# Start-up of a fused transformer kernel: another order for the first tile pair, a folded weight matrix from split halves, another order in a grouped attention

## What was changed

Four parts. The start-up: the product of `Wq` and `Wk` is done from float32r halves in three products, and the bias terms are formed by two rounds of four matmuls of 32 output rows each, which lie beside each other in the array, and then gathered by short products after `a2(0)`. The first body: it has an order of its own (`body_first`), in which the cross-attention of tiles 0 and 1 is laid into itself and the weight halves are made alongside. `a2(1)` goes to another bank, the value product of tile 0 too, and half of the value product of tile 1 stands in front of the state products of tile 0. Every body: VectorE's rotary step waits for the q and the k products one by one. The grouped attention: another order on TensorE, ScalarE and VectorE.

```diff
@@ TensorE
             pe.wait_ge(s["vecs_in"], 16)
+            mqk_bank = (psTb, psB0, psB1, psB2)
             for k in range(DK):
-                pe.wait_ge(s[f"wqk_in{k}"], 32)
+                pe.wait_ge(s["qk_hi"], 2 * k + 2)
                 for it in range(DK):
-                    last = nc.tensor.matmul([psTb, psB0, psB1, psB2][it], Wq[:, k, it * P:(it + 1) * P], Wk[:, k, :],
-                                            start=(k == 0), stop=(k == DK - 1))
+                    nc.tensor.matmul(mqk_bank[it], WqHi[:, k, it * P:(it + 1) * P], WkHi[:, k, :], start=(k == 0), stop=False)
+                pe.wait_ge(s["qk_lo"], 2 * k + 2)
+                for it in range(DK):
+                    c = slice(it * P, (it + 1) * P)
+                    nc.tensor.matmul(mqk_bank[it], WqHi[:, k, c], WkLo[:, k, :], start=False, stop=False)
+                    last = nc.tensor.matmul(mqk_bank[it], WqLo[:, k, c], WkHi[:, k, :], start=False, stop=(k == DK - 1))
                     if k == DK - 1:
                         last.then_inc(s["p_m"], 1)
...
+            def row_parts(dst, bias_col, w):
+
+                for k in range(DK):
+                    last = nc.tensor.matmul(dst[HD * k:HD * k + HD, :], vec[:, bias_col + k:bias_col + k + 1].broadcast_to([P, HD]),
+                                            w[:, k, :], start=True, stop=True)
+                last.then_inc(s["p_vec"], 1)
+
             pe.wait_ge(s["consts_in"], 16)
             a1(0)
-            for it in range(DK):
-                for k in range(DK):
-                    nc.tensor.matmul(psA1[:, it:it + 1], Wk[:, k, it * P:(it + 1) * P], vec[:, V_BQ + k:V_BQ + k + 1],
-                                     start=(k == 0), stop=(k == DK - 1))
-            pe.wait_ge(s["p_prod"], 1)
-            for k in range(DK):
-                last = nc.tensor.matmul(psA1[:, 4:5], ones, prod[:, k:k + 1], start=(k == 0), stop=(k == DK - 1))
-            last.then_inc(s["p_vec"], 1)
-
-            def u_row():
-
-                for k in range(DK):
-                    last = nc.tensor.matmul(psM, vec[:, V_BK + k:V_BK + k + 1].broadcast_to([P, P]), Wq[:, k, :],
-                                            start=(k == 0), stop=(k == DK - 1))
-                last.then_inc(s["p_vec"], 1)
+            row_parts(psM, V_BQ, Wk), row_parts(psA1, V_BK, Wq)
+
+            def fold_vectors():
+
+                pe.wait_ge(s["p_prod"], 1)
+                pe.wait_ge(s["p_vece"], 1)
+                for it in range(DK):
+                    nc.tensor.matmul(psM[:, it:it + 1], cb_rows[:, it * P:(it + 1) * P], quarter[:, :], start=True, stop=True)
+                nc.tensor.matmul(psM[:, 4:5], ones, bqbk_part[:, :], start=True, stop=True).then_inc(s["p_vec"], 1)
+                pe.wait_ge(s["p_vece"], 2)
+                nc.tensor.matmul(psTb, quarter.broadcast_to([P, P]), u_rows, start=True, stop=True).then_inc(s["p_vec"], 1)
...
-            def body(i, first=False, last=False):
-
-                b1(i)
-                if first:
-                    pe.wait_ge(s["w_lo"], 3 * DK)
-                    pe.wait_ge(s["filled"], 4)
-                    pe.wait_ge(s["p_me"], DK + 1)
-                else:
-                    b6(i - 1)
-                b2qk(i), a3(i + 1)
+            def body(i, last=False):
+
+                b1(i), b6(i - 1), b2qk(i), a3(i + 1)
                 last or a1(i + 2)
                 b2v_begin(i), a4(i + 1), b2v_end(i), a5(i + 1), b3(i), a6(i + 1)
...
+            def body_first():
+
+                a3(1)
+                pe.wait_ge(s["wv_in"], 16)
+                a7_first(range(2)), a4(1), a7_first(range(2, DK)), a5(1, range(3)), b1(0), a5(1, range(3, DK)), a1(2)
+                pe.wait_ge(s["b_t1e"], 1)
+                pe.wait_ge(s["w_lo"], DK)
+                qkv(0, range(2))
+                pe.wait_ge(s["a_t1e"], 3)
+                a6(1), qkv(0, range(2, DK)).then_inc(s["b_qk"], 1)
+                pe.wait_ge(s["w_lo"], 2 * DK)
+                qkv(1).then_inc(s["b_qk"], 1)
+                pe.wait_ge(s["w_lo"], 3 * DK)
+                b2v_begin(0), b2v_end(0), a2(2, range(1))
+                pe.wait_ge(s["w_lo"], 4 * DK)
+                a7_part(1, range(2))
+                pe.wait_ge(s["filled"], 4)
+                pe.wait_ge(s["p_me"], DK + 1)
+                b3(0), a2(2, range(1, 2)), b4(0), a7_part(1, range(2, DK)), b5(0), a2(2, range(2, DK))
+                pe.wait_ge(s["w_lo"], 5 * DK)
 
             pe.wait_ge(s["p_me"], DK)
-            a2(0), u_row()
-            pe.wait_ge(s["p_vece"], 1)
-            a3(0), a1(1), a4(0)
-            pe.wait_ge(s["wv_in"], 16)
-            a5(0), a6(0), a7(0, first=True), a2(1)
-            body(0, first=True)
+            a2(0), fold_vectors()
+            a3(0), a1(1), a2(1, range(2), psB0), a4(0), a2(1, range(2, 3), psB0), a5(0), a2(1, range(3, DK), psB0), a6(0)
+            body_first()
...
-            prob_t(0), prob_t(1), weighted(0), prob_t(2), weighted(1), prob_t(3), weighted_t(0), weighted(2)
+            prob_t(0), prob_t(1), weighted(0), weighted(1), prob_t(2), weighted_t(0), prob_t(3), weighted(2)
             weighted_t(1), weighted(3), weighted_t(2), weighted_t(3)
@@ ScalarE
+            for k in range(DK):
+                act.wait_ge(s[f"wqk_in{k}"], 32)
+                copy(WqHi[:, k, :], Wq[:, k, :], "qk_hi")
+                copy(WkHi[:, k, :], Wk[:, k, :], "qk_hi")
...
             a1(1), a3(0), a4(0)
+            a5(0), a2(1, psB0), a6(0, first=True)
             act.wait_ge(s["wqkv_in"], 16)
-            weights(0, 4), a5(0), a6(0, first=True), weights(4, 12)
+            weights(0, 7), a3(1), weights(7, 10), a4(1), weights(10, 12)
             for k in range(DK):
                 copy(WvHi[:, k, :], WvT[:, k, :], "w_hi")
-
-            def body(i, first=False, last=False):
+            b1(0), a5(1), a1(2), a6(1), b2(0), b2v(0), b3(0)
+            act.wait_ge(s["wloop_in"], 32)
+            for k in range(DK):
+                copy(WoutHi[:, k, :], Wout[:, k, :], "w_hi")
+            b5(0), a2(2)
...
-            values(1), values(0), exps(0), values(3), exps(1), values(2), prob_t(0), exps(2), prob_t(1), exps(3)
-            prob_t(2), rows(0, (0, 1)), prob_t(3), rows(1, (0, 1)), outs(0)
+            values(1), values(0), exps(0), values(3), exps(1), values(2), prob_t(0), prob_t(1), exps(2), exps(3)
+            rows(0, (0, 1)), prob_t(2), rows(1, (1,)), outs(0), prob_t(3)
@@ VectorE
             def b_turn(n):
 
-                wait(dve, "b_qk", n + 1)
...
                 for w in range(2):
+                    wait(dve, "b_qk", 2 * n + w + 1)
...
+            for k in range(DK):
+                for i, (lo, w, hi) in enumerate(((WqLo, Wq, WqHi), (WkLo, Wk, WkHi))):
+                    dve.wait_ge(s["qk_hi"], 2 * k + i + 1)
+                    v.tensor_tensor(lo[:, k, :], w[:, k, :], hi[:, k, :].bitcast(F32), ALU.subtract).then_inc(s["qk_lo"], 1)
...
-            weights(0, 9), a_out(0), b_norm(0), weights(9, 12)
+            weights(0, 7), a_score(1), weights(7, 8), a_rsum(1), weights(8, 10), a_out(0), b_norm(0), a_norm(2)
...
+            b_low(0), weights(10, 12)
+            for k in range(DK):
+                dve.wait_ge(s["w_hi"], 3 * DK + k + 1)
+                v.tensor_tensor(WvLo[:, k, :], WvT[:, k, :], WvHi[:, k, :].bitcast(F32), ALU.subtract).then_inc(s["w_lo"], 1)
+            a_low(1), b_turn(0), b_rope(0), b_feat(0), a_rowc(2), b_state(0)
+            for k in range(DK):
+                dve.wait_ge(s["w_hi"], 4 * DK + k + 1)
+                v.tensor_tensor(WoutLo[:, k, :], Wout[:, k, :], WoutHi[:, k, :].bitcast(F32), ALU.subtract).then_inc(s["w_lo"], 1)
+            b_div(0), a_out(1), b_norm(1, lin=0)
...
-            scaled(0), scaled(1), normalised(0), scaled(2), normalised(1), scaled(3), normalised(2), normalised(3)
-            outs(0), rows(2), outs(1), rows(3), outs(2), outs(3)
+            scaled(0), scaled(1), normalised(0), normalised(1), scaled(2), scaled(3), normalised(2), normalised(3)
+            rows(1), outs(0), rows(2), outs(1), rows(3), outs(2), outs(3)
```

More of the change, by code:

```diff
@@ L148, in build @@
         qT = qbuf[:, 0:4096].rearrange("p (b c) -> p b c", b=B)
+        WqHi, WqLo = over("WqHi", "late", 0, [DK, D]), over("WqLo", "late", 2048, [DK, D])
+        WkHi, WkLo = over("WkHi", "late", 4096, [DK, D]), over("WkLo", "wloop", 0, [DK, D])
         WvHi = over("WvHi", "qbuf", 0, [DK, D])
@@ L201, in build @@
         ve2, rstd2, mhalf2 = small("ve2", 2), small("rstd2", 2), small("mhalf2", 2)
-        cbs, bqbk, prod = small("cbs", 4), small("bqbk", 1), small("prod", 4)
+        cbs, bqbk, vectors = small("cbs", 4), small("bqbk", 1), small("vectors", 6)
         btmp, beta = small("btmp", 1), small("beta", 1)
+        prod, bqbk_part, quarter = (vectors[:, lo:hi] for lo, hi in ((0, 4), (4, 5), (5, 6)))
+        cb_rows, u_rows = (kvb[:, :, :, :].rearrange("p b g c -> p (b g c)")[:, i * D:(i + 1) * D] for i in range(2))
```

(87 more changed lines are left out.)

20 lines of the change are left out of this document (7 added, 13 removed).

## The program it belongs to

```python
x = x + xattn(layernorm(x), ctx, ctx, phi, phi, phi, ...)   # changed: its start-up and first tiles
x = x + attn(layernorm(x), W_qkv, W_out)                    # changed: its first tile
x = x + ffn(layernorm(x), ...)                              # changed: one order in its attention

def xattn(q_in, k_in, v_in, phi_risk, phi_prio, phi_impl, Wq, bq, Wk, bk, Wv, bv, ...):
    Q, K, V = q_in @ Wq.T + bq, k_in @ Wk.T + bk, v_in @ Wv.T + bv
    att = einsum('bsd,btd->bst', Q, K) * d ** -0.5 + beta_risk * phi_risk + beta_prio * phi_prio - beta_impl * phi_impl
    return einsum('bst,btd->bsd', softmax(att), V)

def attn(x, W_qkv, W_out):                                  # linear attention, 16 heads of 32
    q, k, v = heads(x @ W_qkv)
    q, k = elu(rope(q) * SCALE) + 1.0, elu(rope(k)) + 1.0
    kv, k_sum = einsum('bhtd,bhtv->bhdv', k, v), k.sum(axis=2)
    return (einsum('bhtd,bhdv->bhtv', q, kv) / maximum(q . k_sum, 1e-6)) @ W_out
```

## The kernel as it stood

| | before |
|---|---|
| median of 3 runs | 690.6 us (687.62 to 690.6) |
| profiled execution | 689.97 us, span 688.2 us |
| TensorE busy | 649.9 us (94%) |
| TensorE weight loads | 505.3 us (73%) |
| VectorE busy | 426.0 us (62%) |
| ScalarE busy | 284.4 us (41%) |
| GpSimd busy | 112.0 us (16%) |
| DMA | 138.40 MB, mean 201 GB/s |

### One profiled run, no edit

The page is one execution under the profiler, slowest core; times in us unless marked ns, Lnnn a source line. Parts: engine busy times, 40 slices in busy tenths (PEclk is TensorE's granted clock), DMA queues, the critical chain, the costliest instruction groups (busy, mean ns, idle before and its releaser), DMA issues.

```text
span 688.2 us, 11414 instructions
## 1 busy us (share of the span) xinstructions
PE 649.9 (94%) x4083; PEld 505.3 (73%) x4083; DVE 426.0 (62%) x1038; ACT 284.4 (41%) x686; POOL 112.0 (16%) x110
## 2 busy tenths in 40 slices
PE   6978999999999999999889788999999999999994
PEld 2726567675857666789768786888888888888883
DVE  0047666556565556858755755766776776777672
ACT  0234413232221317542444324555555555555551
POOL 0022020101112010000202370411111111111111
PEclk9999999999999999999899899999999999999998
DMA  8969937153351700112801967888787888888811
GB/s 296 424 221 381 283 166 260 49 210 136 123 198 61 259 1 1 61 43 81 356 13 15 222 240 234 266 289 284 279 285 274 279 292 285 291 280 279 282 27 19
DMA packets 31513, 138.40 MB, mean 201 GB/s; under 512 B 9963, under 2 KB 11883, under 8 KB 24701
## 3 DMA queue, kind: packets, MB, share of 16 engines
q1 hardware_dynamic: 26076, 127.92, 51.1%
q0 software_dynamic: 5408, 10.11, 6.9%
HBM read 120.53 MB, written 18.95 MB: 203 GB/s over the span
## 4 chain that ended last, share of the span: by engine, by line
PE 60%; issue 28%; DVE 5%; POOL 3%; ACT 1%; DMA 1%; POOLq 0%; SPq 0%; DVEq 0%
PE bank L792 20%; PE bank L812 5%; PE bank L801 4%; PE bank L814 4%; PE bank L813 4%; PE bank L405 3%; PE bank L755 2%; PE bank L414 2%; PE bank L741 1%; PE bank L592 1%; POOL x_all L1089 1%; PE bank L593 1%; PE bank L594 1%; POOL rstd L1071 1%; PE bank L516 1%
## 5 line engine op out<-in xcount | busy, mean ns | idle before, releaser
L792 PE MATMUL bank<-scratch,stream 128*128 128x160 f32 x1024 | 143.7, 301 | 2.2 <-ACT scratch L1040 1.3
L792 PEld LDWEIGHTS bank<-scratch,stream 128*128 128x128 f32 x1024 | 141.1, 190 | 5.4 <-ACT scratch L1040 1.6
L1598 DVE TENSOR_TENSOR w2lo<-stream,w2hi 128x512 fp32r<-128x512 f32 x128 | 87.7, 685 | 40.9 <-ACT w2hi L1034 40.9
L1034 ACT ACTIVATE w2hi<-stream 128x512 fp32r<-128x512 f32 x128 | 77.1, 614 | 0.0
L1146 POOL DMA_INDIRECT out<-late,tokens x16 | 21.8, 1365 | 203.2 <-DVE late L1586 203.2
L812 PE MATMUL bank<-w2hi,h1hi 128*128 128x512 f32 x128 | 52.0, 406 | 0.0
L1600 DVE TENSOR_TENSOR h1lo<-scratch,h1hi 128x128 fp32r<-128x128 f32 x128 | 37.4, 292 | 20.9 <-ACT h1hi L1042 20.8
L814 PE MATMUL bank<-w2hi,h1lo 128*128 128x512 f32 x128 | 50.1, 391 | 0.0
L813 PE MATMUL bank<-w2lo,h1hi 128*128 128x512 f32 x128 | 49.8, 389 | 0.0
L1071 POOL TENSOR_TENSOR rstd<-ve,mhalf 128x1 f32<-128x1 f32 x24 | 13.2, 551 | 218.2 <-DVE ve L1169 218.2
L846 ACT ACTIVATE stage<-bank 128x512 f32<-128x512 f32 x18 | 10.8, 598 | 88.2 <-PE bank L405 86.0
(11 more groups left out here) (232 smaller groups left out, 1190.9 us busy)
## 6 DMA issues: line engine op xcount, KB each, us to landing
stream<-w SPq DMA_DIRECT2D x32, 2048.0 KB, 8.0
stream<-ctx_tr SPq DMA_DIRECT2D x8, 2048.0 KB, 7.7
stream<-ctx_nat SPq DMA_DIRECT2D x8, 2048.0 KB, 7.7
dispatched<-stageB SPq DMA_DIRECT2D x1, 5120.0 KB, 28.9
late<-dispatched SPq DMA_DIRECT2D x15, 256.0 KB
stream<-wqkv SPq DMA_DIRECT2D x1, 3072.0 KB, 24.5
stage<-phi SPq DMA_DIRECT2D x8, 256.0 KB, 7.5
out<-x_all SPq DMA_DIRECT2D x1, 2048.0 KB, 7.3
```

The costliest lines, as they stand in the source:

```text
L792: last = nc.tensor.matmul(bank[2 + f % 2][:, 0:CAP], W1[q][:, k, f * P:(f + 1) * P], bufT[q][:, k, :], start=(k == order[0]), stop=(k == o ...
L1034: nc.scalar.activation(w2hi[:, f, :], W2[q][:, f, :], ACT.Copy).then_inc(s["m_w2hi"], 1)
L1598: v.tensor_tensor(w2lo[:, f, :], W2[q][:, f, :], w2hi[:, f, :].bitcast(F32), ALU.subtract).then_inc(s["m_w2lo"], 1)
```

## On the chip

The kernel now needs 0.92% less time.

The change makes the kernel faster: 682.84 us, median of five runs (681.24 to 683.9), against 690.13 us (687.62 to 690.6) before, of five runs too. The ratio is 0.9908, 95% interval 0.9889 to 0.9927. The profiled execution took 681.24 us, span 679.4 us, and is the fastest of its five; that of before (689.97 us, span 688.2 us) lies near its median. The two traces therefore differ by 8.8 us where the medians differ by 7.3 us.

The account below looks back on a forecast made before the run. The prediction took TensorE to bound the kernel nearly everywhere (649.9 of 688.2 us busy). It summed 6.9 us from the start-up and 3.5 us from the first tiles to 10.4 us, and forecast 680 us, with 675 to 686 us holding 8 times in 10.

Parts of the forecast that it names:

- the start-up: Time before the first body's tile 0 scores: fold, bias products, a2(0) and row product together counted as 6.9 us saved.
- the first tiles: From the tile 0 scores on: reordered work fills TensorE's 7 us idle, late waits eat part; net -3.5 us.
- The fold: Start-up: float32 product of 16.58 us becomes 48 split products, ending near 21 instead of 22.3 us; -1.5 us.
- The one-column products: Start-up bias products: 3.63 us become some 1.8 us of row products, and a short product goes; -2.5 us.
- a2(0): Start-up: slowed to 5.45 us right behind the one-column bias products, it should need about 3.8 us; -1.5 us.
- The row product: Start-up: the 3.60 us row product shrinks to a wait of about 2.2 us; -1.4 us.
- The wait for the first halves: Start-up, ahead of the split fold's products: about 1 us added for the first high and low halves.
- the slow beginning: Start-up, split fold: some 2.5 us added for a slow beginning like the present one.
- the late context of tile 1: First tiles: the tile 1 context, loaded behind Wqkv, arrives just in time, near 43 us.
- The two waits: First tiles: about 2 us for the rotary chain and about 2 us for VectorE's output-weight remainders, eating the early work's saving.
- The grouped attention's order: Grouped attention: the new order counted as 0 to -0.5 us.
- The earlier start of the rotary step: Steady loop: VectorE's earlier rotary step counted as nothing, because TensorE bounds the loop.

## Review

### Why the prediction was right in its range, and where it was wrong

The measured outcome comes from the start-up. With the new start-up alone in the old kernel, the second body began 7.53 us earlier (83.16 for 90.69 us) and the kernel took 683.65 us, ratio 0.9919 (0.9889 to 0.9948), against 0.9908 (0.9889 to 0.9927) with the whole change. Within the start-up, the bias terms by rows alone took it to 685.36 us, ratio 0.9945 (0.9928 to 0.9963); the fold from split halves adds the rest. With the start-up put back and everything else kept, the kernel took 687.52 us, ratio 0.997 (0.995 to 0.9989). The prediction of 680 us, with a range of 675 to 686 us, held the measured 682.84 us; its sum of 10.4 us was too large against 7.3 us between the medians. Two errors partly cancel in it: the start-up was sized 0.65 us too small, and the first tiles 2.6 us too large.

*The start-up was put at -6.9 us; right, 7.55 us in the traces.* Its terms, start to start. The fold was put at -1.5 us, and the transposes behind it moved from 22.15 to 19.50 us, -2.65. The one-column products were put at -2.5 us: they took 4.38 us with the short product behind them, and the eight row products take 1.86, -2.52. a2(0), tile 0's product with the folded matrix, was put at -1.5 us, and went from 5.29 to 3.67 us, -1.62. The row product, thought to shrink to a wait of 2.2 us, leaves a piece of 2.67 us (gathering products and a wait) where there was 3.52, -0.85 for -1.4. The fold was the term that was sized too small. Its own pieces, 11, 1 and 2.5 us from 5.73 us on, give an end at 20.2 us and not near 21. The wait for the first halves cost 1.5 us for 1, but the slow beginning only 1.3 us for 2.5: from the first product at 7.19 us to the transposes at 19.50 us lie 12.31 us, where 48 products at the loop's 0.23 us make 11.0. A float32 product is two records, 0.44 us apart in the value product of tile 0 (3.51 us for eight); the three float32r products in its place take 0.69 us at the loop's distance.

*a2(0) was called slow because it stood behind one-column products.* Shown: with the bias terms changed alone, and the float32 fold kept, its 32 records took 3.84 us for 5.45, and the granted clock of the stretch, 0.68 before, was 1.00. All eight traces fall this way: 5.45 us in the two kernels with the one-column products, 3.84 us in the six with row products. Just before that fall TensorE had been busy for 4.70 of 4.70 us, and its weight loads too, so a full busy share in the profile did not prevent it. The one-column products were dear as well: 0.11 us for a record (3.63 us for 32), where a record of a2(0) with 128 columns took 0.12 us (3.84 us for 32). That the row products are so cheap is the array used in parts: 16 records of 512 columns took 1.92 us, 0.12 us each. The Trainium skill, "TensorEngine Tiling (Array Packing)", section "Tiling Modes", says that four tiles of 128 x 32 work beside each other; the trace agrees, for 0.12 us is about a quarter of the 0.46 us that such a record takes alone (3.67 us for the eight of the tile 0 value product).

*The first tiles were put at -3.5 us; wrong, they gave 0.94 us.* This is the step that failed. The state products of tile 0 were expected near 69 us and stood at 72.29. Its terms do not add up either: from 80.10 to 69 us are 11.1 us, 4.2 more than its start-up, and 2.3 us of work done early against waits of up to 4 us make this 2.5 to 4.5 us. The prediction named the late context of tile 1 as the limit, near 43 us; the score product did wait 2.36 us for it and started at 45.22. But taking this wait away alone gave nothing. With Wqkv's load cut to a quarter, the score product started at 44.00 us, and the second body at 82.12 instead of 82.20. What the prediction didn't count is the order inside VectorE: seven weight remainders, 4.72 us, are issued ahead of the reading of tile 1's score, so it was read at 49.28 us and, with the earlier context, at 49.21. They stand late because ScalarE makes the first high half only at 43.95 us, behind its work for tile 0; VectorE is idle for 8.58 us until then. With three remainders in front, and the light load, it was read 1.41 us earlier after the start of its product, and 0.89 us of that arrived at the second body.

The prediction wanted to fill the 7 us in which TensorE stood still between the score product of tile 0 and the first qkv product. Counted to the start of the second body, where both kernels have done the same work, its idle time did not shrink; it grew, from 7.38 to 9.08 us. Its busy time fell by 2.64 us (47.53 to 44.89), at a granted clock of 1.00 for 0.94. So even the 0.94 us came by another way than the one forecast. The other traces agree: with the old first body TensorE was busy for 47.48 to 48.66 us here, with the new one for 44.89 us in four kernels and for 46.54 us in the fifth. After the score product of tile 1 it is VectorE that has the work: between the score product of tile 1 and the second body VectorE is busy 30.67 of 36.98 us, and TensorE waits for it ahead of the state products (0.93 us), the last transposes of tile 0 (1.33 us) and the second body (0.62 us). The two waits that the prediction expected behind VectorE's work, of 2 us each, were there and shorter.

*The grouped attention's order was put at 0 to -0.5 us; no gain shows.* In the profiled executions it looked larger, 24.14 for 26.04 us up to the output projection. But the stretch from there to the last one-hot products was 1.51 us longer, with a granted clock of 0.70 in its last 17 us, where it had been 0.78 in the last 16. With the old order put back the kernel took 681.86 us, no more than with the new one, and that clock was 0.70 as well, so the order is not what lowers it. Over both stretches four kernels with the new order took 73.24 to 74.29 us, four with the old one 73.44 to 73.86.

*The earlier start of the rotary step in the loop was put at nothing; nothing shows.* No run changes it alone. From the start of the second body on, 597.2 to 597.6 us remain in the three kernels without it and 597.2 to 598.2 us in the five with it.

### What to carry to other kernels

Before you fill an idle engine with work that is moved forward, write down the order of every other engine through the same stretch: an in-order engine that has its own batch of work in front of the one short instruction on the chain is the limit, and a wait on a late load beside it may cost nothing. Compare TensorE's busy and idle time over the same work, too: here the new order left it idle for longer, and gained by the clock alone. A float32 product with a single moving column cost as much here as one with 128, and TensorE's clock was lower right behind a row of them; make such a term by rows, with the vector as the stationary operand and the array in parts. Judge an order inside one stage by the timed runs, since here a stage looked 1.9 us shorter in one trace while the next was 1.5 us longer.

### What the runs showed that was not expected

The granted clock falls in some executions and not in others over the same instructions. The first 16 records of tile 1's product with the folded matrix that took 2.05 us in four profiled kernels with the new first body took 3.25 us in the fifth, the one with the light Wqkv load and fewer remainders ahead of the score, where the granted clock was 0.79 from 33 to 41 us. In the kernel with the light load alone, whose work up to there is the same, it was 1.00. The busy time of this stretch, first of the one and then of the other (TensorE, weight loads, VectorE, ScalarE, GpSimd, then granted clock, DMA share, GB/s):

```profile
33.00:41.00 8.00, 6.54 (x38) 5.62 (x40) 2.45 (x8) 1.89 (x4) 1.70 (x2) 0.79 0.80 300
```

```profile
33.00:41.00 8.00, 6.94 (x46) 4.66 (x48) 2.06 (x8) 1.89 (x4) 1.70 (x3) 1.00 0.79 297
```

The Trainium skill, "TensorE: Matmul & The Clock Gate", section "What's actually happening", says that the count of slow products at a kernel's start differs from run to run, by the phase of the hardware's activity watch; here a like difference between executions shows in the middle of the kernel; that it has the same cause isn't shown.

The same product can take longer where only what stands before it has moved. The value-side product of tile 0 (exponentials times context) in the old order took 5.35 us at 44.29 us in the kernel before and at 36.55 us with the new start-up, but 6.08 us at 39.02 us with the bias terms alone; in the new order, with tile 1's product with the folded matrix laid ahead of it, it took 3.65 us in all five profiled kernels, though in one the clock fell just before it. That is 1.70 us of the 2.64 us by which TensorE's busy time fell in the new first body. Which idle stretch brings the clock down stays open.
